# Routing weights by a power on GpSimd, and the weight cast moved behind two silus

### What is the reference?

```python
logits = xf @ w_router
probs = jax.nn.softmax(logits, axis=-1)
topw, topi = jax.lax.top_k(probs, TOP_K)
topw = topw / jnp.sum(topw, axis=-1, keepdims=True)
combine = jnp.sum(jax.nn.one_hot(topi, NUM_EXPERTS, dtype=xf.dtype) * topw[..., None], axis=1)
g = jax.nn.silu(jnp.einsum('td,xdh->txh', xf, wg))
u = jnp.einsum('td,xdh->txh', xf, wu)
eo = jnp.einsum('txh,xhd->txd', g * u, wd)
out = jnp.einsum('txd,tx->td', eo, combine)
```

### Which lines change?

The shift by the largest logit, the exponential on ScalarE, and the softmax's sum and division are gone. VectorE copies the logits out of PSUM and takes the two largest from them, and their difference (second minus first). GpSimd raises e to that difference, `ratio`. The two weights are 1 / (1 + ratio) and ratio / (1 + ratio). Apart from this, in the odd units from 3 on, ScalarE's cast of the next expert's weights comes behind the unit's first two silus instead of ahead of them.

```diff
 # GpSimd, at the start of the stage
+            pool.memset(euler[:, :], math.e).then_inc(euler_set, 1)
+            pool.wait_ge(euler_set, 1)
+            pool.wait_ge(diff_done, 1)
+            pool.tensor_tensor(ratio[:, :], euler[:, :], diff[:, :], ALU.pow).then_inc(ratio_done, 1)
             split(2)
 # ScalarE
-            def exponentials():
-                act.wait_ge(chain, 2)
-                act.activation(prob[:, :, :], prob[:, :, :], ACT.Exp).then_inc(exp_done, 1)
             for u in range(UNITS):
+                silu(u, 0)
+                silu(u, 1)
                 if u % 2 and u + 1 < UNITS and u >= 3:
                     weights_high((u + 1) // 2)
-                silu(u, 0)
-                silu(u, 1)
                 high(u, 0)
                 silu(u, 2)
-                if u == 0:
-                    exponentials()
                 high(u, 1)
 # VectorE
-            def shifted_logits():
+            def keep_logits():
                 dve.wait_ge(logits_done, 1)
-                logits = psum[:, 7, 0:NT * NE].rearrange("p (t e) -> p t e", e=NE)
-                own(dve.tensor_reduce(hi[:, :], logits, AX, ALU.max))
-                own(dve.tensor_tensor(prob[:, :, :], logits, wide(hi[:, :]), ALU.subtract))
+                own(dve.tensor_copy(prob[:, :, :], psum[:, 7, 0:NT * NE].rearrange("p (t e) -> p t e", e=NE)))
             def two_largest():
-                dve.wait_ge(exp_done, 1)
-                own(dve.tensor_reduce(total[:, :], prob[:, :, :], AX, ALU.add))
-                own(dve.reciprocal(total[:, :], total[:, :]))
-                own(dve.tensor_tensor(prob[:, :, :], prob[:, :, :], wide(total[:, :]), ALU.mult))
                 own(*[dve.max(top[:, t, :], prob[:, t, :]) for t in range(NT)])
+                dve.tensor_tensor(diff[:, :], top[:, :, 1], top[:, :, 0], ALU.subtract).then_inc(diff_done, 1)
                 own(*[dve.max_index(at[:, t, :], top[:, t, :], prob[:, t, :]) for t in range(NT)])
             def share():
-                own(dve.tensor_copy(atf[:, :, :], at[:, :, :]),
-                    dve.tensor_tensor(total[:, :], top[:, :, 0], top[:, :, 1], ALU.add))
+                dve.wait_ge(ratio_done, 1)
+                own(dve.tensor_copy(atf[:, :, :], at[:, :, :]), dve.tensor_scalar(total[:, :], ratio[:, :], 1.0, None, ALU.add))
                 own(dve.reciprocal(total[:, :], total[:, :]),
                     *[dve.tensor_tensor(pick[:, k, :, :], wide(atf[:, :, k]),
                                         iota[:, :].unsqueeze(1).to_broadcast([P, NT, NE]), ALU.is_equal) for k in range(2)])
+                own(dve.tensor_tensor(ratio[:, :], ratio[:, :], total[:, :], ALU.mult))
             def combine():
-                own(*[dve.tensor_tensor(pick[:, k, :, :], pick[:, k, :, :], wide(top[:, :, k]), ALU.mult) for k in range(2)])
-                own(dve.tensor_tensor(pick[:, 0, :, :], pick[:, 0, :, :], pick[:, 1, :, :], ALU.add))
-                dve.tensor_tensor(comb[:, :, :].rearrange("p e t -> p t e"), pick[:, 0, :, :], wide(total[:, :]), ALU.mult)\
+                own(*[dve.tensor_tensor(pick[:, k, :, :], pick[:, k, :, :], wide(w[:, :]), ALU.mult)
+                      for k, w in ((0, total), (1, ratio))])
+                dve.tensor_tensor(comb[:, :, :].rearrange("p e t -> p t e"), pick[:, 0, :, :], pick[:, 1, :, :], ALU.add)\
                     .then_inc(comb_done, 1)
```

More of the change, by code:

```diff
@@ L1922, in experts @@
         prob, top, at, atf = sb("prob", [NT, NE]), sb("top", [NT, 8]), sb("at", [NT, 8], U32), sb("atf", [NT, 8])
-        hi, total, pick, iota = sb("hi", [NT]), sb("total", [NT]), sb("pick", [2, NT, NE]), ch["iota8"]
+        euler, diff, ratio, total, pick, iota = sb("euler", [NT]), sb("diff", [NT]), sb("ratio", [NT]), sb("total", [NT]), sb("pick", [2, NT, NE]), ch["iota8"]
         loaded = stage_semaphores(nc, ch, "loaded0", "loaded1")
         weight_in = stage_semaphores(nc, ch, "weight_in0", "weight_in1")
-        logits_done, chain, exp_done, comb_done, comb_turned, comb_kept, rows_out = stage_semaphores(
-            nc, ch, "logits_done", "chain", "exp_done", "comb_done", "comb_turned", "comb_kept", "rows_out")
-        w_high, w_low = stage_semaphores(nc, ch, "w_high", "w_low")
+        logits_done, chain, diff_done, ratio_done, comb_done, comb_turned, comb_kept, rows_out = stage_semaphores(
+            nc, ch, "logits_done", "chain", "diff_done", "ratio_done", "comb_done", "comb_turned", "comb_kept", "rows_out")
+        w_high, w_low, euler_set = stage_semaphores(nc, ch, "w_high", "w_low", "euler_set")
         stats_done, agg_done, var_done, root_done, normed, stored = stage_semaphores(
@@ L2184, in _ @@
                 if u == 0:
-                    shifted_logits()
+                    keep_logits()
                 elif u == 1:
```

### What does the profiler show before the change?

The page is one execution under the profiler, slowest core; times in us unless marked ns, Lnnn a source line. Parts: engine busy times, 40 slices in busy tenths (PEclk is TensorE's granted clock), DMA queues, the critical chain, the costliest instruction groups (busy, mean ns, idle before and its releaser), DMA issues. The chain is left out here.

```text
span 471.2 us, 10783 instructions
## 1 busy us (share of the span) xinstructions
PE 410.1 (87%) x4183; PEld 279.1 (59%) x4183; DVE 340.2 (72%) x748; ACT 293.6 (62%) x541; POOL 187.9 (40%) x152
## 2 busy tenths in 40 slices
PE   5999888988946767989997789899989889999992
PEld 2466326565633554777776536645657668888871
DVE  4488798667977975557546669887876777777776
ACT  1788586639937663776764469548866646656550
POOL 5662394544313702373513274256210115455411
PEclk9999999999997789999999999999999999999996
DMA  3741000000000001200000300000000132231101
GB/s 112 199 122 26 0 0 3 0 2 1 3 1 1 0 1 23 58 3 19 23 9 2 100 4 3 1 1 3 3 2 0 52 136 96 96 94 46 45 0 46
DMA packets 23373, 15.74 MB, mean 33 GB/s; under 512 B 9541, under 2 KB 22042, under 8 KB 23322
## 3 DMA queue, kind: packets, MB, share of 16 engines
q1 hardware_dynamic: 22488, 14.69, 10.6%
q10 hardware_dynamic: 834, 0.37, 0.3%
HBM read 14.49 MB, written 0.56 MB: 32 GB/s over the span
## 5 line engine op out<-in xcount | busy, mean ns | idle before, releaser
L382 POOL TENSOR_TENSOR Kx<-KT,head_of 128x1024 f32<-128x1024 f32 x32 | 60.4, 1896 | 41.0 <-PE psum L848 26.0
L713 DVE TENSOR_REDUCE mx<-psum 128x16 f32<-128x1024 f32 x32 | 39.1, 1223 | 23.3 <-PE psum L848 23.1
L2125 DVE TENSOR_TENSOR psum<-psum,sg 128x512 f32<-128x512 f32 x48 | 33.4, 699 | 26.5 <-PE psum L1518 16.1
L2083 ACT ACTIVATE sg<-psum 128x512 f32<-128x512 f32 x48 | 28.3, 595 | 25.5 <-PE psum L1518 25.3
L600 ACT ACTIVATE Pr<-Pr 128x512 f32<-128x512 f32 x64 | 36.8, 624 | 6.1 <-DVE Pr L722 4.6
L1516 PE MATMUL psum<-XH,WH 128*128 128x512 f32 x96 | 38.5, 401 | 1.4 <-DVE PL L2129 1.0
L1517 PE MATMUL psum<-XL,WH 128*128 128x512 f32 x96 | 37.9, 395 | 0.0
L1518 PE MATMUL psum<-XH,WL 128*128 128x512 f32 x96 | 37.9, 395 | 0.0
L614 ACT ACTIVATE PT<-psum 128x512 f32<-128x512 f32 x64 | 34.7, 595 | 1.9 <-PE psum L872 0.4
L872 PE MATMUL psum<-identf,Pr 128*128 128x128 f32 x256 | 33.9, 275 | 1.9 <-ACT Pr L600 1.2
L848 PE MATMUL psum<-Kx,QT 64*64 64x512 f32 x256 | 34.6, 614 | 0.9 <-ACT QT L364 0.9
(11 more groups left out here) (349 smaller groups left out, 1051.1 us busy)
## 6 DMA issues: line engine op xcount, KB each, us to landing
weight<-routing_rows SPq DMA_DIRECT2D x8, 512.0 KB, 4.4
We<-in_L_ffn_wg_dram SPq DMA_DIRECT2D x8, 192.0 KB, 2.4
We<-in_L_ffn_wu_dram SPq DMA_DIRECT2D x8, 192.0 KB, 2.5
We<-in_L_ffn_wd_dram SPq DMA_DIRECT2D x8, 192.0 KB, 4.0
QKr<-in_L_attn_w_qkv_dram SPq DMA_DIRECT2D x32, 32.0 KB, 1.8
ffw<-in_L_attn_ff_w_dram SPq DMA_DIRECT2D x2, 256.0 KB, 3.2
C<-in_ctx_dram SPq DMA_DIRECT2D x1, 512.0 KB, 4.6
bw<-in_L_ffn_w_dram SPq DMA_DIRECT2D x2, 256.0 KB, 4.0
```

The costliest lines, as they stand in the source:

```text
L382: return pool.tensor_tensor(ch["Kx"][:, t % 2, :, :], ch["KT"][:, tile_cols(t)].unsqueeze(1).to_broadcast([P, 8, P]), ch["head_of"][:, :]. ...
L713: dve.tensor_reduce(mx[:, s, :], scores_of(s), AX, ALU.max).then_inc(max_done, 1)
L2125: dve.tensor_tensor(psum[:, HC + c, :], psum[:, HC + c, :], sg[:, c, :], ALU.mult).then_inc(prod_done, 1)
```

### How long did it take before?

| | |
|---|---|
| median of 3 runs | 475.84 us (475.45 to 476.02) |
| profiled execution | 473.13 us |
| its span | 471.2 us |
| mean granted TensorE clock | 0.974 |
| PE busy, whole span | 410.1 us, 87% |
| 375 to 400 us | PE 23.46, DVE 17.29, ACT 14.51, POOL 9.18 us busy |
| 400 to 430 us | PE 30.00, DVE 21.80, ACT 18.91, POOL 13.83 us busy |

### Did it help?

The kernel now needs 0.53% more time.

| | before | after |
|---|---|---|
| median of 20 runs, us | 474.42 (471.05 to 476.06) | 476.88 (473.51 to 479.65) |
| ratio | | 1.0053, 95% interval 1.0034 to 1.0071 |
| profiled execution, us | 473.13 | 479.55 |
| its span, us | 471.2 | 477.4 |
| mean granted TensorE clock of it | 0.974 | 0.966 |

A forecast was written before the change was run, and what follows sets the result against it. TensorE was taken as the bound where the change acts, except at the start, where it waits for VectorE's and ScalarE's routing. Terms -1.5 + 0.6 + 2.25 = +1.35 us gave 477.2 us, range 475.2 to 478.4.

The forecast's parts named there:

- The start of the stage: Routing before unit 1's down: one table load and the exponential removed on ScalarE; down of unit 1 about 1.5 us earlier.
- The power on GpSimd: In the routing, behind VectorE's eight index searches (1.2 us): should take one or two microseconds, and nothing waits for it.
- The cast in unit 3: Ahead of the first product copy and third silu: VectorE's first scaling, which releases TensorE at 380.16, about 0.6 us later.
- The split of expert 2: GpSimd's split of expert 2's weights: has a whole unit more and stays hidden, so no cost.
- A wait for the split weights at the start of a unit: Split ends 407.94, TensorE wants it at 407.53: some 0.45 us for each of experts 3 to 7, 2.25 us.
- the sum: Whole change: -1.5 at the start, +0.6 in unit 3, +2.25 for split waits, making +1.35 us; slower given 0.60.

### Why was the prediction right in direction and too small in size?

The last stage of the kernel works in 16 units, two for each expert; TensorE does the gate and up products of a unit ("up") ahead of the down product of the unit before it. The forecast was 477.2 us from a kernel that had measured 475.84 (+1.35 us), with a range of 475.2 to 478.4. The kernel measured 476.88 us, beside 474.42 for the kernel before in the same runs: +2.5 us, 0.53%, with 1.6 to 3.4 as the interval. That 477.2 and 476.88 lie so near is in part luck: the time of before was taken 1.4 us too high, and the change 1.1 us too small.

The main cause is the one forecast: the weight cast behind two silus makes GpSimd's split end after TensorE needs it, at the start of five units, which costs 2.8 us. With the cast moved alone the kernel was 0.94% slower (0.67 to 1.22); with the new routing alone it was 0.19% quicker (0.40% quicker to 0.02% slower). With the new routing and the cast late only where those five waits come, it was 0.26% slower (0.03 to 0.49).

Point by point:

- The start of the stage, forecast at 1.5 us gained: 1.82 us in the trace, by the distance from the first routing matmul to down of unit 1 (18.44 us before, 16.62 after). No exponential and no table load stood ahead of the second high-part copy any more, which came 1.57 us sooner, and VectorE's part was shorter: its last product of the routing came 1.82 us sooner (368.83 us before; 369.97 less 2.96 after). The forecast counted one table load; a second one, of 1.28 us, stood ahead of unit 1's first silu and went too, and so did two waits of TensorE for a low part, 1.0 us together. How much of the 1.82 each of these made was not separated.
- The table load took 1.28 us in the trace of before. The Trainium skill, "ScalarE: Activation LUTs", section "What ACT_TABLE_LOAD costs", has about 1,283 ns for the load and 1,380 ns more for a drain. The trace agrees on the load and not on the drain: the exponential starts 1.29 us after the load does, and the engine had gone on working until 0.02 us ahead of the load.
- The power on GpSimd, forecast to be hidden: it took 1.64 us and ended 1.4 us before VectorE used it.
- The cast in unit 3, forecast to make the wait ahead of down of unit 2 longer by 0.6 us: 0.62 us.
- The split of expert 2, which follows that cast, was forecast to stay hidden because it had a whole unit more. It stayed hidden, ending 2.76 us ahead of its matmul, but the reason was wrong: its cast stands one unit ahead of its use like the later ones, and TensorE came late to it because of its wait ahead of down of unit 2.
- A wait for the split weights at the start of a unit, forecast at some 0.45 us, five times, 2.25 us. The positions that the forecast worked from give 0.41 (the split ends at 407.94, the matmul is due at 407.53). The wait was 0.46 us, but each cost 0.56, because the first matmul after a wait holds up the next by 0.34 us and not 0.23. Two units took 13.16 us instead of 12.60. Five times 0.56 is 2.8. This term was too small by 0.55 us.
- What the sum left out is TensorE's clock. It took a wait as its own length only. The cast in unit 3 makes the wait ahead of down of unit 2 grow from 1.54 to 2.14 us, and behind the longer wait the granted clock was at half, the 1.2 GHz level, for some 3.4 us in the profile after (0.57 on average over 4 us). Where this happens it costs 1.55 us: the 20 steps between matmuls behind the wait take 6.28 us, and 4.73 in a trace with the same wait and no fall. It is not in every execution: five profiles had a wait of 2.0 to 3.3 us there, and four of them show the half clock; three had 1.5 us and none shows it. One minus the mean granted clock, times the span, is the clock that a run lost: over all timed runs with a recorded clock it was 14.7 us in the 62 runs of kernels with a late cast in unit 3, and 13.4 in the 76 of those without, a difference of 1.25 us before rounding (a run's value scatters by some 1.5 us, which makes the error of the difference 0.3). In time that is about 1.1 us, an estimate by 1.55 us for 1.7 us of clock.
- The Trainium skill, "TensorE: Matmul & The Clock Gate", section "Loop structure matters more than you think", says that a long DMA wait between every matmul lets the engine go cold. Here a single wait, for VectorE, was followed by the half clock in four of five profiles.

The sum with the measured terms is -1.8 + 0.6 + 2.8 + 1.1 = +2.7 us, inside the measured 1.6 to 3.4. Without the clock it would be +1.6, at the lower edge. With the cast done twice in unit 3, for a wait of 3.3 us, the kernel was 0.45% slower (0.27 to 0.63) where the waits alone gave no difference, and this is what shows the clock's part apart from the changed kernel.

The traces close the sum without the scatter of the times. This is the last stage in each profile, from TensorE's first gate matmul to its last transposes, against 110.33 us before, and the parts that its own distances give (routing, longer wait in unit 3, waits for split weights, fall of the clock; the waits are 2.7 together where two units took 13.14 us and not 13.16):

| kernel | last stage, us | difference | parts |
|---|---|---|---|
| changed | 113.50 | +3.17 | -1.8 + 0.6 + 2.8 + 1.55 = +3.15 |
| new routing alone | 108.52 | -1.81 | -1.8 |
| cast moved alone | 115.24 | +4.91 | 0.6 + 2.7 + 1.55 = +4.85 |
| new routing, cast late in unit 3 alone | 109.10 | -1.23 | -1.8 + 0.6 = -1.2 |
| new routing, cast late where the five waits come | 111.27 | +0.94 | -1.8 + 2.7 = +0.9 |
| new routing, cast in unit 3 alone, one instruction later still | 110.54 | +0.21 | -1.8 + 0.5 + 1.55 = +0.25 |
| new routing, cast late in unit 3 alone and done twice | 111.87 | +1.54 | -1.8 + 1.8 + 1.55 = +1.55 |

What stays open: the routing alone gained 0.9 us in the time where the trace has 1.8; the interval reaches 1.9, and with the lost clock taken off each run the gain is 1.5 (error 0.4), so this may be scatter. A run meant to keep the cast late in unit 3 without the longer wait did not do so (it delayed the third silu, and the wait was 2.0 us), so whether a late cast with a short wait leaves the clock alone wasn't seen. Why the fall comes behind the same wait in one execution and not in another isn't shown either, nor are falls tied to this place: every profile has some in earlier stages, which the change doesn't touch.

### What carries over to other kernels?

Before moving a copy on ScalarE behind more urgent work, follow what it feeds to the engine that is the bound: here GpSimd's subtraction had ended 2.1 us before TensorE needed it, the copy that it follows was moved back by 2.5 us, and the wait came back in each of five experts. Two changes handed in together should be timed apart: the routing gained 1.8 us in the trace and the moved cast lost more. When adding up a wait of TensorE, look at the granted clock behind it as well as at the length of the gap.

### What did the runs show of the hardware that was not expected?

- A matmul of 512 columns that follows a wait (0.46 us by the distances between starts) holds back the next one by 0.34 us, where in an unbroken row it is 0.23 us.
- The falls of the granted clock ahead of the last transposes all have one size in these eight profiles: 1.7 us of clock, or two or three times that where several stand together. Behind down of unit 2's wait, where TensorE is busy, one costs 1.55 us of time. In the profile after it came about 1.3 us behind the end of the 2.14 us wait, with the matmuls between at the full level. With the cast moved alone the same wait was followed by it at once, and in one profile of the same wait it didn't come.
- The same kernel's runs scatter by about 1% (471.05 to 476.06 us over 20 runs of the kernel before), and their mean granted clock scatters too (0.968 to 0.977 over 52 runs); the two go together only in part. Differences of a few tenths of a per cent need the trace's distances between starts beside the times.
- GpSimd's power on 128x8 elements took 1.64 us, with other values than the square roots that before used it for; those took 1.66 at most at that size.
